# Selector products spread the last batch's softmax inverses, and the last output projection moves ahead of the second batch's turn and router

## The chip, the cores and the metric

The kernel runs on one NeuronCore of a Trainium2 chip. The core has TensorE (PE in the profile: matmuls and weight loads), VectorE (DVE), ScalarE (ACT), GpSimd (POOL) and SyncE (SP, which here only issues transfers). Each engine takes its own instructions in order, and they meet at semaphores. Sixteen DMA engines carry the transfers that SP, ACT and POOL issue. The metric is the device time of one execution in microseconds (us); less is better.

## The reference, cut to what matters

```python
x = x + attention(layernorm(x))          # x is 4 x 1024 x 256; 16 heads of 16; causal softmax
    # probs = softmax(scores); ctx = probs @ v; return ctx @ W_O
x = x + experts(layernorm(x))            # 8 experts, the best two per token
    # logits = xf @ Wr / temp; topw, topi = top_k(logits, 2); topw = softmax(topw)
    # h = xf @ W1[e] + b1[e]; a, g = split(h); y = (a * silu(g)) @ W2[e] + b2[e]
    # out += y * (weight of expert e for this token)
```

## The kernel before, in words

The program is one launch with three stages. Projections (to about 60 us) and attention (to about 590 us) come first. Attention leaves, for each of four batches of 1024 tokens, the unnormalised context of all heads (`ctx` in device memory) and the softmax denominators (`den`).

The second stage is the **route** (class `Route`). For each batch b it does these steps; those of batch 0, and batch 1 up to its projection, run inside attention's last part, the rest from 590 us to 672 us in the code of `Route.sync`, `.gpsimd`, `.vector`, `.scalar` and `.tensor`, one method for each engine, whose order is written out by hand:

- **Inverse.** SP loads the denominators as a 128 x 128 tile (`load_den`); `invert` on DVE takes reciprocals into `inv_den`. Before the change SP stores that tile to device memory (`store_inverse`) and reads it back twice, each value copied to the 16 rows of its head (`load_scale`), as `c_scale`.
- **Scale and project.** SP loads the context (`load_heads`); `scale_heads` on DVE multiplies it by `c_scale` in four pieces; `project` on PE multiplies by W_O, 32 matmuls of 256 columns in four steps t.
- **Residual.** SP loads the batch's x into one of two buffers, `x2[b % 2]` (`load_x`); `residual` on DVE adds the projection, and takes statistics (`statistics`, `moments`). SP stores the sum (`store_x2`).
- **Normalise.** ACT takes a root (`root`), DVE makes rstd and shift from it (`shift`), and `normalise` on ACT writes eight normalised pieces into `first_row[b % 2]`. After the fourth, sixth and eighth piece and once more, `normalise(1)` and `normalise(2)` also copy a transposed piece out of a PSUM bank (`evacuate`), and wait for it if PE has not made it yet. Each two pieces add one to the semaphore `xn_ok`.
- **Turn and router.** `turn` on PE transposes two pieces (t = 0..3), `router` multiplies the transposed pieces by Wr (8 columns). `choose` on DVE picks two experts for each token, `counts` on PE and `slots` on DVE give each its row number.
- **Scatter.** POOL writes the rows to `slot_rows` in device memory by indirect transfers, eight for the first choice and eight for the second (`scatter`, L1253).

Two rules of the code matter below. A load of x into a buffer waits until the batch that used it is normalised:

```python
sp.wait_ge(self.xn_ok, (b - 1) * PAIRS)        # in load_x, for b >= 2
```

and `normalise(b)` for b >= 2 waits until the rows of batch b - 2, which lie in the same `first_row` buffer, have been written out:

```python
act.wait_ge(self.first_in_slot[b % 2], 16 * BT * (b // 2))
```

The third stage, the **experts** (from 672 us), takes 71 tiles of 128 rows. For a tile ACT reads its level (which batches' rows it needs) and its row number from tables that `full_tiles` and `tables` on DVE have written, and starts the load (`load`); PE transposes the tile, ACT and DVE split it into a high and a low part (`rows_high`, `rows_rest`), and PE does the up and down products.

Of the kernel before, what the change touches and what calls it, by code (L numbers as in the profile page):

```python
# [13 lines left out]
F32 = mybir.dt.float32  # L14
# [3 lines left out]
ALU = mybir.AluOpType  # L18
# [3 lines left out]
P = 128  # L22
# [926 lines left out]
class Route:  # L949


    def __init__(self, nc, life, early, freed, low, bias, banks, dram, x, w_o, w_r, temp, b_dram, weights, loaded,
# [15 lines left out]
        self.heads = freed("c_heads", [P, DC, SEQ])  # L968
        self.x2 = [freed("c_x2_0", [P, BT, D])]
# [22 lines left out]
        self.tile_f = early.beside("c_den_in0", "r_tile_f", [P, TABLE])  # L992
        self.stats = early("c_stats", [P, BT, 6])
# [55 lines left out]
        self.scale_in_ok = sem("c_scale_in_ok")  # L1049
        self.heads_ok = sem("c_heads_ok")  # L1050
# [26 lines left out]
        self.tables_ok = sem("r_tables_ok")  # L1077

# [32 lines left out]

    def load_heads(self, sp, b):
# [3 lines left out]
        sp.dma_start(self.heads[:], context[b * D:(b + 1) * D, :].rearrange("(c p) n -> p c n", p=P)).then_inc(  # L1116
            self.heads_in_ok, 16)
# [178 lines left out]
    def vector(self, dve):  # L1296
# [22 lines left out]

        def residual(b):  # L1320
# [12 lines left out]
            last = statistics(b, PAIRS - 1)  # L1333
            then(last)

# [109 lines left out]
        def full_tiles():  # L1445
# [4 lines left out]
            for n, (filled, count) in enumerate(((self.filled_two[:], self.full_two[:]),  # L1450
# [12 lines left out]
                                           scalar=self.full_two[0:1, 0:1], in1=level[:], op0=ALU.is_ge, op1=ALU.add)  # L1463
# [5 lines left out]
        def tables():  # L1469
# [17 lines left out]
            then(nc.vector.tensor_reduce(tile_f[:], passed[:], AX.X, ALU.add))  # L1487

# [13 lines left out]
            then(nc.vector.tensor_scalar(self.fresh[:], same[:], -16.0, 16.0, ALU.mult, ALU.add))  # L1502
            then(nc.vector.tensor_tensor(passed[:], passed[:],
                                         self.jump[:].unsqueeze(1).to_broadcast([P, TABLE, SEGMENTS]),
                                         ALU.mult))
            then(nc.vector.tensor_reduce(tile_f[:], passed[:], AX.X, ALU.add))
            then(nc.vector.tensor_tensor(same[:], self.row_of_tile[:], tile_f[0:1, :], ALU.add))
            nc.vector.tensor_scalar(self.tile_row[:], same[:], float(EXPERTS * REGION), None,
                                    ALU.min).then_inc(self.tables_ok, 1)
# [45 lines left out]
    def scalar(self, act):  # L1555
# [34 lines left out]
        normalise(1, True)  # L1590
        self.exponent(act, 1)
        root(2)
# [27 lines left out]
    def project(self, pe, b, t):  # L1620
# [9 lines left out]
        for i in range(2):  # L1630
            for c in range(DC):
                last = self.nc.tensor.matmul(self.project_bank(b, t)[:, i * D:(i + 1) * D],  # L1632
                                             self.heads[:, c, (2 * t + i) * P:(2 * t + i + 1) * P],
# [51 lines left out]

    def tensor(self, pe):
# [3 lines left out]
        for t in range(PAIRS):  # L1690
            self.project(pe, 2, t)
        for t in range(PAIRS + 1):
# [5 lines left out]
        for t in range(PAIRS):  # L1698
            self.project(pe, 3, t)
# [15 lines left out]
def expert_phase(nc, block, life, route, weights, dram, room, banks, bias, loaded, out):  # L1715
# [214 lines left out]
    def _(act):  # L1930
        def load(n, c):

            act.wait_ge(y_ok, n + 1)
            level = act.value_load(entry(route.tile_level, n), min_val=1, max_val=3)
            act.wait_ge(landed, level)
# [42 lines left out]
        act.wait_ge(route.tables_ok, 1)  # L1978
        route.rows_written(act, BATCH - 2)
        route.tokens_written(act)  # L1980
        for n in range(AHEAD):
            load(n, n)
        rows_high(0, 0)
# [5 lines left out]
    def _(pe):  # L1989
# [79 lines left out]
        pe.sem_inc(y_ps_ok, 1)  # L2069
        pe.wait_ge(route.tables_ok, 1)  # L2070
        rows_turned(0, 0)
# [64 lines left out]
```

## Time and profile before

| | |
|---|---|
| time, median of 3 runs | 1050.59 us (1050.54 to 1053.52) |
| the profiled execution | 1052.46 us, of which its span is 1050.5 us |
| busy over the span | PE 958.5 us (91%), DVE 783.3 us (75%), ACT 554.9 us (53%), POOL 506.4 us (48%) |
| granted TensorE clock, mean | 0.939 of full speed |

The shares of busy time are averages over three unlike stages, and do not say what the route costs. The route is read from the chain of waits and the timeline between 590 and 672 us; all times there are counted from the span's start.

### The profile page before, as it was taken

What the parts mean: (1) busy time and instruction counts of PE and PEld (TensorE: products, weight loads), DVE (VectorE), ACT (ScalarE), POOL (GpSimd) and SP (SyncE); (2) the same over time, 40 slices, a digit from 0 to 9 for tenths busy, and PEclk for the clock granted to TensorE, in tenths of its full rate; (3) what the DMA queues carried; (4) which work ended last, traced back from release to release, by engine and by line L of the source; (5) the groups of instructions that cost most, each with busy time, mean ns of one, the idle gap of its engine ahead of it and who ended that gap; (6) DMA issues with size and microseconds to landing.
All of it is one profiled execution on the core that took longest, in us unless ns stands there. A gap on an engine that the chain in (4) does not pass through costs nothing.

```text
span 1050.5 us, 21901 instructions
## 1 busy us (share of the span) xinstructions
PE 958.5 (91%) x5804; PEld 574.3 (55%) x5805; DVE 783.3 (75%) x2291; ACT 554.9 (53%) x1202; POOL 506.4 (48%) x972
## 2 busy tenths in 40 slices
PE   4999899999999999999989945399999999999993
PEld 2443243333333333333345545288788888888883
DVE  3775999999999999999966466477666666676762
ACT  1555077777777777777753624144334334434431
POOL 5655435666666666666533655542222323233232
PEclk9999589999999999999998965699999999999997
DMA  3779966594868867643455588643545375333332
GB/s 98 231 249 238 214 132 152 93 272 94 263 148 218 254 157 206 149 92 69 112 142 177 186 234 303 209 124 57 131 127 135 50 201 144 55 50 56 54 50 35
DMA packets 107729, 156.53 MB, mean 149 GB/s; under 512 B 26944, under 2 KB 82240, under 8 KB 105088
## 3 DMA queue, kind: packets, MB, share of 16 engines
q1 hardware_dynamic: 83696, 128.03, 45.3%
q0 software_dynamic: 13296, 17.77, 10.0%
q10 hardware_dynamic: 10656, 9.78, 3.5%
q8 instruction: 35, 0.57, 0.2%
q14 instruction: 46, 0.38, 0.1%
HBM read 90.46 MB, written 64.69 MB: 148 GB/s over the span
## 4 chain that ended last, share of the span: by engine, by line
PE 78%; DVE 8%; DMA 6%; ACT 3%; issue 2%; POOL 1%; ACTq 1%; DVEq 0%; SPq 0%; POOLq 0%
PE bank L860 13%; PE bank L881 13%; PE bank L842 13%; PE bank L2020 6%; PE bank L2022 5%; PE bank L2021 5%; DMA e_rows<-slot_rows 3%; PE bank L2050 3%; PE bank L2052 3%; PE bank L2051 3%; PE bank L2034 3%; PE bank L1632 2%; DVE a_xn L314 2%; PE a_ckv L363 2%; PE bank L1996 1%
## 5 line engine op out<-in xcount | busy, mean ns | idle before, releaser
L816 ACT ACTIVATE b_prob<-bank 128x512 f32<-128x512 f32 (+3 forms) x768 | 311.7, 507 | 78.5 <-PE bank L860 77.8
L842 PE MATMUL bank<-b_k_st,b_q_st 96*128 96x512 bf16 (+3 forms) x768 | 255.6, 346 | 5.5 <-DVE b_neg_max L770 1.7
L770 DVE CUSTOM_DVE_ANT_0 bank<-bank,b_mask_max 128x256 f32<-128x256 f32 (+3 forms) x512 | 241.4, 509 | 22.1 <-PE bank L842 22.1
L860 PE MATMUL bank<-b_q_st,b_k_st 99*128 99x512 bf16 (+3 forms) x768 | 242.1, 332 | 4.0 <-ACT b_prob L816 2.0
L726 POOL TENSOR_SCALAR_AFFINE_SELECT b_prob<-b_prob 128x128 f32<-128x128 f32 x512 | 146.0, 298 | 188.4 <-ACT b_prob L816 183.8
L1846 POOL DMA_INDIRECT out_dram<-e_y,e_token x71 | 110.5, 1556 | 242.2 <-issue 139.4
L773 DVE TENSOR_REDUCE b_neg_max<-bank 128x1 f32<-128x512 f32 x256 | 175.5, 686 | 13.2 <-PE bank L842 11.0
L881 PE MATMUL bank<-b_prob,b_v_aug 128*32 128x512 f32 (+3 forms) x1536 | 146.3, 500 | 0.0
L842 PEld LDWEIGHTS bank<-b_k_st,b_q_st 96*128 96x128 bf16 x768 | 75.8, 99 | 109.3 <-DVE b_neg_max L770 52.3
L860 PEld LDWEIGHTS bank<-b_q_st,b_k_st 99*128 99x128 bf16 x768 | 74.5, 98 | 106.0 <-ACT b_prob L816 79.0
L2020 PE MATMUL bank<-w_ring,e_rowsT_hi 128*128 x284 | 125.8, 443 | 4.1 <-DVE e_rowsT_lo L1871 2.4
L2022 PE MATMUL bank<-w_ring,e_rowsT_lo 128*128 x284 | 113.5, 400 | 0.0
L2021 PE MATMUL bank<-w_ring,e_rowsT_hi 128*128 x284 | 113.4, 399 | 0.0
L1949 ACT ACTIVATE e_gate<-e_g_sum 128x512 f32<-128x512 f32 x71 | 44.8, 631 | 128.4 <-DVE e_g_sum L1887 128.4
L1894 DVE TENSOR_TENSOR e_hidden<-e_hidden,e_gate 128x512 f32<-128x512 f32 x71 | 49.2, 693 | 55.5 <-ACT e_gate L1949 55.4
L2050 PE MATMUL bank<-w_ring,e_hiddenT_hi 128*128 x284 | 80.3, 283 | 4.6 <-DVE e_hiddenT_lo L1900 4.6
L2052 PE MATMUL bank<-w_ring,e_hiddenT_lo 128*128 x284 | 80.7, 284 | 0.0
L2051 PE MATMUL bank<-w_ring,e_hiddenT_hi 128*128 x284 | 80.2, 282 | 0.0
L881 PEld LDWEIGHTS bank<-b_prob,b_v_aug 128*32 128x32 f32 x1536 | 40.5, 110 | 71.7 <-issue 52.0
L1945 ACT ACTIVATE e_rowsT_hi<-bank 128x256 fp32r<-128x256 f32 x72 | 27.7, 385 | 96.4 <-PE bank L1996 77.7
L527 POOL TENSOR_TENSOR w_ring<-w_raw,w_ring 128x256 fp32r<-128x256 f32 x96 | 70.0, 729 | 8.1
L770 DVE DVE_READ_ACCUMULATOR2_ANT b_neg_max<- 128x1 f32 x512 | 72.7, 142 | 0.0
(203 smaller groups left out, 1469.4 us busy)
## 6 DMA issues: line engine op xcount, KB each, us to landing
w_parts<-w_ring SPq DMA_DIRECT2D x10, 1536.0 KB, 7.3
w_ring<-w_parts SPq DMA_DIRECT2D x10, 1024.0 KB, 7.7
e_rows<-slot_rows ACTq DMA_DIRECT2D x74, 129.0 KB, 2.1
w_raw<-in_L_ffn_W SPq DMA_DIRECT2D x8, 1024.0 KB, 5.7
ctx_cols<-b_ctx_out SPq DMA_DIRECT2D x16, 512.0 KB
q_parts<-a_part_q SPq DMA_DIRECT2D x8, 768.0 KB, 4.0
k_parts<-a_part_k SPq DMA_DIRECT2D x8, 768.0 KB, 4.8
b_q_st<-q_parts SPq DMA_DIRECT2D x16, 384.0 KB, 5.1
```

The lines of the kernel that those rows point to most:

```text
L726: nc.gpsimd.affine_select(out=prob[n % NP][:, 0:P], in_=prob[n % NP][:, 0:P], compare_op=ALU.is_ge, fill=0.0, base=0, pattern=[[1, P]], ch ...
L770: nc.vector.tensor_tensor_reduce(scores, scores, mask_max[:, HALF - width:HALF], -1.0, -MASKED, ALU.add, ALU.min, to).then_inc(max_done, 1)
L773: nc.vector.tensor_reduce(to, scores, AX.X, ALU.max, negate=True).then_inc(max_done, 1)
L816: nc.scalar.activation(prob[n % NP][:, 0:width], prob_ps[n % NS][:, 0:width], ACT.Exp, scale=SCALE).then_inc(prob_ok, 1)
L842: nc.tensor.matmul(out[:, 0:width], q_st[g % RING][0:STACK, h, i * P:(i + 1) * P], k_st[g % RING][0:STACK, h, half * HALF:half * HALF + wi ...
L860: nc.tensor.matmul(prob_ps[n % NS][:, 0:width], k_st[g % RING][0:MAXROWS, h, j * P:(j + 1) * P], q_st[g % RING][0:MAXROWS, h, q0:q0 + widt ...
L881: mm = nc.tensor.matmul(acc_ps[32 * h:32 * h + 2 * HD, first:first + width], v_aug[g % 2][:, j, h, :, :].rearrange("p r s -> p (r s)"), pr ...
L2020: nc.tensor.matmul(out_ps[:], x_hi[:, chunk], moving(slot, 0, at, FF), start=(d == 0), stop=False)
L2021: nc.tensor.matmul(out_ps[:], x_hi[:, chunk], moving(slot, 1, at, FF), start=False, stop=False)
L2022: last = nc.tensor.matmul(out_ps[:], x_lo[:, chunk], moving(slot, 0, at, FF), start=False, stop=(d == DC - 1))
L2050: nc.tensor.matmul(y_ps[c % 2], h_hi[:, chunk], moving(slot, 0, at, D), start=(f == 0), stop=False)
L2052: last = nc.tensor.matmul(y_ps[c % 2], h_lo[:, chunk], moving(slot, 0, at, D), start=False, stop=(f == FC - 1))
```

## The change

Three things change.

1. For the last batch (b = 3) the inverses are no longer stored and read back. DVE builds a tile of zeros and ones from the identity (`select_heads`, one copy of 128 x 2048), and PE multiplies it with `inv_den` (`spread_inverse`, 16 matmuls of 128 columns), which puts each inverse on the 16 partitions of its head, in four PSUM banks. DVE multiplies the context from there (`scale_last_heads`). The context of batch 3 gets a buffer of its own in the space of `w_raw`, so that its load waits for no projection.
2. PE does `project(3)` before `turn(1)` and `router(1)`. DVE does the last batch's scaling and residual, `shift(2)` and `moments(3)` before `choose(1)` and `slots(1)`. ACT does `root(2)` before `exponent(1)`.
3. At the start of the experts, `tables` writes the row numbers before the expert numbers; ACT reads the first three levels ahead, and `rows_high(0)` stands after the second load instead of the third; PE transposes the first tile before it waits for the tables.

```diff
     def load_heads(self, sp, b):
-        if b:
+        if 0 < b < BATCH - 1:
             sp.wait_ge(self.proj_ok, b * PAIRS)
...
         self.load_den(sp, 3)
-        self.store_inverse(sp, 3)
-        self.load_scale(sp, 3)
         self.load_heads(sp, 3)
         self.load_x(sp, 3)
+        sp.wait_ge(self.x_in_ok[1], 32)
         self.store_x2(sp, 2)
...
                 if b == 2 and t == 1:
+                    select_heads()
                     self.invert(dve, 3)
...
+        def select_heads():
+
+            dve.wait_ge(self.pv_ok, TOTAL)
+            columns = self.ident[:].rearrange("p (h t) -> p t h", t=BT).unsqueeze(3)
+            nc.vector.tensor_copy(self.selectors.rearrange("p t (h d) -> p t h d", d=HD),
+                                  columns.to_broadcast([P, BT, HEADS, HD])).then_inc(self.selectors_ok, 1)
...
         moments(2)
+        scale_last_heads()
+        residual(3)
+        shift(2)
+        dve.wait_ge(self.shift_ok, 2)
+        moments(3)
         choose(1)
         slots(1)
         filled_by_two()
-        scale_heads(3)
-        shift(2)
-        residual(3)
-        moments(3)
         shift(3)
...
+        root(2)
         self.exponent(act, 1)
-        root(2)
         copy(1)
         normalise(2, True)
...
+    def spread_inverse(self, pe, k):
+
+        c = k % DC
+        if k == 0:
+            pe.wait_ge(self.selectors_ok, 1)
+            pe.wait_ge(self.inv_den_ok, BATCH)
+        pe.wait_ge(self.x2_ok, 2 * PAIRS + k + 1)
+        for i in range(CHUNK // P):
+            block = k // DC * (CHUNK // P) + i
+            last = self.nc.tensor.matmul(self.wide[k][:, i * P:(i + 1) * P], self.selectors[:, block, c * P:(c + 1) * P],
+                                         self.inv_den[:], start=True, stop=True)
+        last.then_inc(self.spread_ok, 1)
...
             self.project(pe, 2, t)
+        for k in range(SCALES):
+            self.spread_inverse(pe, k)
+        for t in range(PAIRS):
+            self.project(pe, 3, t)
         for t in range(PAIRS + 1):
             if t < PAIRS:
                 self.turn(pe, 1, t)
...
         self.counts(pe, 1)
-        for t in range(PAIRS):
-            self.project(pe, 3, t)
...
         for n in range(AHEAD):
-            load(n, n)
-        rows_high(0, 0)
+            load(n, n, levels[n])
+            if n == 1:
+                rows_high(0, 0)
```

On PE, behind the branch that ends attention, the program before stood so (`c_wo,c_heads` is a projection, `m_ident,c_first_row` a turn, `c_wr,c_xnT` a router, `r_chosen` the counts):

```order
L1632 MATMUL bank<-c_wo,c_heads 128x256 x16
L1645 MATMUL bank<-m_ident,c_first_row_704 128x128 x8
L1661 MATMUL bank<-c_wr,c_xnT_693 128x8 x4
...
L1669 MATMUL bank<-r_chosen,r_before 128x64
L1670 MATMUL bank<-r_chosen,r_ones 128x64
L1632 MATMUL bank<-c_wo,c_heads 128x256 x16
L1645 MATMUL bank<-m_ident,c_first_row_703 128x128 x8
```

The same place now (`c_inv_den,w_raw` is the spreading, `c_wo,w_raw` the projection of batch 3):

```order
L1661 MATMUL bank<-c_wo,c_heads 128x256 x16
L1724 MATMUL bank<-c_inv_den,w_raw 128x128 x16
L1661 MATMUL bank<-c_wo,w_raw 128x256 x16
L1674 MATMUL bank<-m_ident,c_first_row_704 128x128 x8
L1690 MATMUL bank<-c_wr,c_xnT_693 128x8 x4
...
L1698 MATMUL bank<-r_chosen,r_before 128x64
L1699 MATMUL bank<-r_chosen,r_ones 128x64
L1674 MATMUL bank<-m_ident,c_first_row_703 128x128 x8
```

The projection of batch 3 has moved from behind the counts of batch 1 to ahead of its first turn.

On SP, at the same point, the transfers before and their waits (`c_x_1_699` is the x of batch 3):

```order
L1094 DMA c_den_in_716<-ctx_dens 128x128 [waits c_inv_den_ok]
L1099 DMA ctx_invs<-c_inv_den 128x128 [waits c_inv_den_ok]
L1109 DMA c_scale<-ctx_invs 128x1x1024 [waits c_heads_ok,c_inv_den_st]
L1109 DMA c_scale<-ctx_invs 128x1x1024
L1116 DMA c_heads<-ctx_cols 128x2x1024 [waits c_proj_ok]
L1125 DMA c_x_1_699<-in_L_attn_x 128x8x256 [waits c_xn_ok,c_x2_st1]
L1130 DMA out_dram<-c_x_0_697 128x8x256 [waits c_x2_ok]
```

And now:

```order
L1101 DMA c_den_in_716<-ctx_dens 128x128 [waits c_inv_den_ok]
L1126 DMA w_raw<-ctx_cols 128x2x1024
L1135 DMA c_x_1_699<-in_L_attn_x 128x8x256 [waits c_xn_ok,c_x2_st1]
L1140 DMA out_dram<-c_x_0_697 128x8x256 [waits c_x2_ok,c_x_in_ok1]
```

Three transfers of the inverses are gone, the context's load waits for nothing, and the load of x waits for the same two semaphores as before.

On ACT, around the normalising of batches 1 and 2 (704 and 703 are the two row buffers, `r_power` is the exponent, `c_second_row` the copy), the program now:

```order
L1614 ACTIVATE c_xnT_695<-bank 128x512 [waits c_xnT_ps_ok]
L1593 ACTIVATE c_root<-c_inv_var 128x8 [waits c_inv_var_ok]
L1577 ACT_TABLE_LOAD
L1577 ACTIVATE r_power<-r_gap 128x8 [waits r_gap_ok]
L1588 ACTIVATE c_second_row_68<-c_first_row_704 128x8x256
L1603 ACTIVATE c_first_row_703<-c_x_0_697,c_shift,c_rstd 128x256 [waits r_second_in_slot,r_first_in_slot0,c_shift_ok]
...
L1603 ACTIVATE c_first_row_704<-c_x_1_699,c_shift,c_rstd 128x256 [waits r_first_in_slot1,c_shift_ok]
```

Only the root has moved, ahead of the exponent; the two normalisings wait for what they waited for before.

## Rows read from the trace of the kernel before

**Rows 1.** The chain of waits, 590 to 675 us: start, duration, what.

```profile
594.45 3.10 DMA c_den_in<-ctx_dens
...
602.25 14.65 DMA c_heads<-ctx_cols
616.92 1.30 DVE c_heads L1317 x2
618.27 9.41 PE bank L1632 x32
...
628.16 0.61 ACT c_xnT L1585
...
633.68 4.04 ACT c_first_row L1574 x8
...
666.59 0.39 ACTq L1938
...
671.18 0.39 ACT e_rowsT_hi L1945
...
672.43 0.79 PE bank L2020
```

**Rows 2.** Timeline of PE and ACT, batch 2's projection and batch 1's normalising.

```profile
590.53 7.15 PE L1632 MATMUL bank<-c_wo,c_heads 128*128 128x256 f32 x32 [0.76 <-issue]
...
598.14 0.60 ACT L1585 ACTIVATE c_xnT<-bank 128x512 f32<-128x512 f32 x1 [3.05 <-PE bank L1645]
...
600.10 1.08 ACT L1574 ACTIVATE c_first_row<-c_x,c_shift,c_rstd 128x256 f32<-128x256 f32 x2
```

**Rows 3.** Timeline of DVE, `shift(1)` (first, last of 5), `residual(2)`, `moments(2)`.

```profile
591.98 0.17 DVE L1374 TENSOR_TENSOR c_newton<-c_root 128x8 f32<-128x8 f32 x1 [5.83 <-ACT c_root L1564]
...
592.79 0.19 DVE L1381 SCALAR_TENSOR_TENSOR c_shift<-c_mv,c_rstd 128x8 f32<-128x8 f32 x1
...
594.86 0.75 DVE L1339 BATCH_NORM_STATS2 c_stats<-c_x 128x6 f32<-128x256 f32 x2
...
598.44 0.63 DVE L1327 TENSOR_TENSOR c_x<-c_x,bank 128x512 f32<-128x512 f32 x1
...
601.67 0.64 DVE L1344 BATCH_NORM_AGGREGATE c_mv<-c_stats 128x2 f32<-128x6 f32 x8
...
602.55 0.20 DVE L1350 RECIPROCAL c_inv_var<-c_var_eps 128x8 f32<-128x8 f32 x1
```

**Rows 4.** DVE groups by shape, 586 to 665 us: busy us, mean ns.

```profile
L1484 DVE TENSOR_TENSOR r_passed<-r_tile_index,r_tiles_end 128x666 f32<-128x666 f32 x1 | 0.9, 853 | 0.0
...
L1476 DVE TENSOR_REDUCE r_tiles<-r_passed 128x8 f32<-128x256 f32 x1 | 0.6, 607 | 0.0
```

**Rows 5.** PE in stretches: stretch, length, busy, granted clock, DMA share, GB/s.

```profile
602.50:603.00 0.50, 0.50 (x4) 0.50 0.36 98
```

**Rows 6.** The four loads of x, 1 MB each (line 1125).

```profile
DMA to landing us min/median/max: 6.0/12.4/18.1
```

**Rows 7.** Timeline of DVE, POOL and SP: batch 1 from `choose` to its rows landed.

```profile
604.79 0.28 DVE L1387 TENSOR_SCALAR r_logits<-bank,c_inv_temp 128x64 f32<-128x64 f32 x1 [2.04 <-PE bank L1661]
...
621.27 0.96 POOL L1253 DMA_INDIRECT slot_rows<-c_first_row,r_slot  x1 [0.30 <-issue]
...
631.71 0.96 POOL L1253 DMA_INDIRECT slot_rows<-c_second_row,r_slot  x1 [0.30 <-issue]
...
635.31 8.38 SPq L1188 DMA_DIRECT2D m_b<-in_L_ffn_b  x16
```

**Rows 8.** Timeline of DVE and PE: the tables, and the first tile's transposition.

```profile
660.43 0.30 DVE L1489 TENSOR_SCALAR r_same<-r_tile_f 1x74 f32<-1x74 f32 x1
...
662.39 0.85 DVE L1503 TENSOR_TENSOR r_passed<-r_passed,r_jump 128x666 f32<-128x666 f32 x1
...
664.41 0.19 DVE L1508 TENSOR_SCALAR m_tile_row<-r_same 1x74 int32<-1x74 f32 x1
...
669.40 0.66 PE L1996 MATMUL bank<-m_ident,e_rows 128*128 128x128 f32 x2 [16.76 <-DMA e_rows<-slot_rows]
```

More of the change, by code:

```diff
@@ L1049, in __init__ @@
         self.scale_in_ok = sem("c_scale_in_ok")
+        self.spread_ok = sem("c_spread_ok")
+        self.selectors_ok = sem("c_selectors_ok")
         self.heads_ok = sem("c_heads_ok")
@@ L1077, in __init__ @@
         self.tables_ok = sem("r_tables_ok")
+        self.tile_row_ok = sem("r_tile_row_ok")
+        self.level_ok = sem("r_level_ok")
     def follow(self, turn_bank, prob_sc_ok, prob_ok, pv_ok, max_done, rows_ok, v_aug_ok, acc_out, ctx_st):
@@ L1110, in load_scale, with heads_of @@
                 self.scale_in_ok, 16)
+    def heads_of(self, b):
+        return self.heads[:] if b < BATCH - 1 else self.last_heads
     def load_heads(self, sp, b):
-        if b:
+        if 0 < b < BATCH - 1:
             sp.wait_ge(self.proj_ok, b * PAIRS)
         context = self.dram["ctx"].rearrange("g (q s) n -> s (g q) n", s=2)[0]
-        sp.dma_start(self.heads[:], context[b * D:(b + 1) * D, :].rearrange("(c p) n -> p c n", p=P)).then_inc(
+        sp.dma_start(self.heads_of(b), context[b * D:(b + 1) * D, :].rearrange("(c p) n -> p c n", p=P)).then_inc(
             self.heads_in_ok, 16)
@@ L1318, in scale_heads, with scale_last_heads @@
                                         self.scale[:, k % DC, half], ALU.mult).then_inc(self.heads_ok, 1)
+        def scale_last_heads():
+            heads = self.last_heads
+            dve.wait_ge(self.heads_in_ok, 16 * BATCH)
+            for k in range(SCALES):
+                dve.wait_ge(self.spread_ok, k + 1)
+                half = slice(k // DC * CHUNK, (k // DC + 1) * CHUNK)
+                nc.vector.tensor_tensor(heads[:, k % DC, half], heads[:, k % DC, half], self.wide[k][:],
+                                        ALU.mult).then_inc(self.heads_ok, 1)
         def residual(b):
@@ L1487, in tables @@
             then(nc.vector.tensor_reduce(tile_f[:], passed[:], AX.X, ALU.add))
+            then(nc.vector.tensor_tensor(passed[:], passed[:],
+                                         self.jump[:].unsqueeze(1).to_broadcast([P, TABLE, SEGMENTS]),
+                                         ALU.mult))
+            then(nc.vector.tensor_reduce(self.jumped, passed[0:1], AX.X, ALU.add))
+            then(nc.vector.tensor_tensor(same[:], self.row_of_tile[:], self.jumped, ALU.add))
+            then(nc.vector.tensor_scalar(self.tile_row[:], same[:], float(EXPERTS * REGION), None, ALU.min))
+            dve.sem_inc(self.tile_row_ok, 1)
             then(nc.vector.tensor_scalar(same[:], tile_f[0:1, :], 0.0, 2.0, ALU.is_equal, ALU.mult))
@@ L1501, in tables @@
             then(nc.vector.tensor_scalar(same[:, 1:TABLE], same[:, 1:TABLE], 1.0, None, ALU.mult))
[L1502 to L1509, printed above, removed]
+            nc.vector.tensor_scalar(self.fresh[:], same[:], -16.0, 16.0, ALU.mult, ALU.add).then_inc(self.tables_ok, 1)
             dve.wait_ge(self.tables_ok, 1)
@@ L1691, in tensor @@
             self.project(pe, 2, t)
+        for k in range(SCALES):
+            self.spread_inverse(pe, k)
+        for t in range(PAIRS):
+            self.project(pe, 3, t)
         for t in range(PAIRS + 1):
@@ L1930, in _, with level_of, load @@
     def _(act):
-        def load(n, c):
+        def level_of(n):
+            return act.value_load(entry(route.tile_level, n), min_val=1, max_val=3)
+        def load(n, c, level=None):
             act.wait_ge(y_ok, n + 1)
-            level = act.value_load(entry(route.tile_level, n), min_val=1, max_val=3)
-            act.wait_ge(landed, level)
+            act.wait_ge(landed, level_of(n) if level is None else level)
             act.sem_inc(load_turn, 1)
@@ L1976, in step @@
                 silu(n, c)
-        act.wait_ge(route.tables_ok, 1)
+        act.wait_ge(route.level_ok, 1)
+        levels = [level_of(n) for n in range(AHEAD)]
         route.rows_written(act, BATCH - 2)
         route.tokens_written(act)
+        act.wait_ge(route.tile_row_ok, 1)
         for n in range(AHEAD):
-            load(n, n)
-        rows_high(0, 0)
+            load(n, n, levels[n])
+            if n == 1:
+                rows_high(0, 0)
         steps(act, step)
```

10 lines of the change are left out of this document (7 added, 3 removed).

## The prediction, made before the change was run

> **What bounds the kernel now.** I read the chain of waits first, because the page's shares mix three stages. Between attention's end and the experts' first product it names a single path [rows 1]: the denominators land at 597.55 (594.45 + 3.10), the inverses go out and come back, the context of batch 3 lands only at 616.90 (602.25 + 14.65), DVE scales it, PE projects it from 618.27 to 627.68, ACT then evacuates batch 2's turn (628.16), normalises batch 3 from 633.68, and PE starts the first expert product at 672.43. The change aims at the 14.65 us transfer. So the question is not whether that wait goes (it does), but what the reordered engines wait for next. For this I read the timelines of ACT, DVE and POOL over the same stretch [rows 2, 3, 7] and followed every semaphore wait in the new order.
>
> **The front half, which gains.** I carry the profiled execution's times forward.
>
> - Selectors. `select_heads` begins when the first statistics of `residual(2)` end, 595.61 [rows 3]. No row shows this copy of 2048 elements. The 666-element operation with a broadcast operand takes 853 ns; at its 1.28 ns an element the copy would take 2.6 us. From below I take a copy that ends before the denominators land at 597.55 and costs nothing; from above the 256-element reduction with a strided operand, 607 ns or 2.4 ns an element [rows 4], which makes 4.9 us. The copy broadcasts along its innermost dimension, as the 853 ns operation does; part of that row is a fixed cost, so I take 2.3 us. It ends at 597.9, `invert` and all behind it on DVE slide by 0.4 us (bounds 0 to 3.0).
> - The statistics of batch 2 then end (602.55 + 0.20 before) at 603.2. The 16 spreading products run meanwhile: the last needs the last addition of `residual(2)` and is done near 601.5.
> - The context's load, now issued near 594.9, should take what a megabyte takes on a quiet queue, 6.0 us [rows 6], and lands near 601, so DVE is the later one.
> - The multiplications start at 603.2, against 616.92: 13.7 us earlier. After two of them (1.35 us, 616.92 to 618.27) PE starts `project(3)` at 604.5.
> - The projection takes 9.41 us when PE has to warm up [rows 1] and 7.15 us at full clock [rows 2]. Before, the granted clock had fallen to 0.50 (1.2 of 2.4 GHz) by 602.50, 4.8 us after the dense products of batch 2 ended at 597.68, although turns and routers ran in between [rows 2, 5]. Now the spreading runs there. I take 9.41 us: the projection ends at 613.9, where it ended at 627.68.
>
> **Where the gain is lost.** `turn(1)` now stands behind this projection on PE. ACT reaches its first `evacuate` of batch 1 near 595 and waits, and half of `normalise(1)` is queued behind that wait. Before, the evacuation began at 598.14 and the last piece ended at 601.18, 3.04 us later [rows 2]. Now it begins 0.48 us after the projection (as 628.16 after 627.68 [rows 1]), at 614.4, and batch 1 is normalised at 617.4. Only then may SP issue the load of batch 3's x, whose buffer batch 1 was using. Quiet, that takes 6.0 us (of four such loads the median is 12.4 [rows 6]): it lands at 623.4. DVE sits in `residual(3)` until then, with all of `choose(1)` behind it. From there:
>
> - `residual(3)`: the first two additions as the one at 598.44 (1.26), statistics (0.75), and the stretch 598.44 to 601.67 (3.23) [rows 3], 5.2 us: 628.6.
> - `shift(2)` 1.0 us (591.98 to 592.98), `moments(3)` 1.1 us (601.67 to 602.75): 630.7. `choose(1)` starts here, against 604.79 [rows 7]: 25.9 us later. Before, it and `slots(1)` lay inside the wait for the context; now nothing covers them.
>
> **What decides.** Two paths lead on from `choose(1)` to `normalise(3)`, which the experts' start follows at a fixed distance.
>
> - POOL. From `choose(1)` to the last indirect transfer of batch 1's first rows took 16.48 us (604.79 to 621.27). From the last transfer of the second rows to SP's next act, which waits for them, took 3.60 us (631.71 to 635.31) [rows 7]. So the first rows have landed 20.1 us after `choose(1)`: 650.8. `normalise(3)` writes into the buffer they are read from and waits for this. Before, they had landed near 624.9, and `normalise(3)` at 633.68 had 8.8 us to spare.
> - ACT and PE. Exponent, copy and then `normalise(2)` follow `choose(1)` on ACT. An estimate from the timeline: exponent, copy and four pieces 8.1 us, the evacuations with PE at half clock 7.0, table load, root and `shift(3)` 2.6; that makes 648.4, ahead of POOL's path by 2.4 us. Should this path take over, it costs its excess only.
>
> So `normalise(3)` starts at 650.8 instead of 633.68 [rows 1], 17.1 us later, and the rest of the route in its unchanged order with it.
>
> **The tables, which gain.** Seven small table rows (660.43 to 662.39) leave the way to the row numbers: 1.96 us. Between the row numbers (664.60) and the first load (666.59) two reads stood on ACT and one remains: half of 1.99, 1.0 us [rows 1, 8]. `rows_high` began 4.59 us after that first load because two more loads were issued ahead of it; now it needs the load (2.81 us to PE's transposition at 669.40) and the transposition (0.66), 3.47 us: 1.1 us [rows 1, 8]. Together 4.0 us. The tables' end, which PE now awaits after the transposition, does not move and lies ahead of it.
>
> **The sum.** +17.1 - 4.0 = +13.1 us at the first expert product. The experts keep their order and I see nothing in them that absorbs it. The profiled execution took 1052.46 us, 1.96 more than its span and 1.87 more than the median of the three runs; 1052.46 + 13.1 = 1065.6, and on the median 1050.59 + 13.1 = **1063.7**.
>
> **Two rules beside the rows.** The row for x's load is 6.0 us. The Trainium skill, DMA: Bandwidth & Descriptors, section "Anatomy of one DMA — SWDGE (gpsimd) path", fits a transfer as 2.0 us and its bytes over 436 GB/s; that is for another issuing path, and an estimate from it is 4.4 us for this megabyte, which would make the time 1062.1. The row stands, since it is this load. For the selector copy the Trainium skill, VectorE: DVE Perf Modes, section "Mode 2×_2P — use both read ports for one tensor", lets a single-source copy in SBUF give two fp32 results a cycle; an estimate at 0.96 GHz is 1.1 us, the copy would be done ahead of the denominators, and the sum would lose its 0.4 us. No row before shows such a copy.
>
> **The rivals.**
>
> - *The other side: faster.* If x of batch 3 were there early, `choose(1)` would not be held. The point that decides: `normalise(3)` may be late by 4.0 us, what the tables give, so `choose(1)` must start by 633.68 + 4.0 - 20.1 = 617.6. At 613.6 or sooner nothing is lost, and the time is 1050.59 - 4.0 = 1046.6. For it speaks that the context really comes 13.7 us sooner. Against it: the load of x needs `xn_ok` at 8, and its last two counts stand behind evacuations that need `turn(1)`, now behind the projection. 4 in 100.
> - *x is in time, but POOL's path still binds.* With x there, `residual(3)` follows the projection, and `shift(2)` and `moments(3)` hold `choose(1)` until the router of batch 1 is done, 6.65 us after the first evacuation (604.79 - 598.14 [rows 2, 7]), near 621.0; rows landed 641.1, 7.4 late, less 4.0: 1054.0. The same evidence is against it. 3 in 100.
> - *The change does not do what it says.* The context might land as late as before, 14.65 us after its issue [rows 1], at 609.5. The multiplications would start 6.3 us later than I have them: 1070. The three transfers that crowded it are gone, so this is the forecast's upper part, not a case of its own. For no change in the time `normalise(3)` would have to be 1 to 7 us late; I see no mechanism for that but the one above. 3 in 100 for that.
> - *The biases become the bound.* SP loads them when batch 1's second rows have landed, 30.5 us after `choose(1)` (635.31 - 604.79 [rows 7]): 661.2. DVE needs them for the first tile near 685. They would have to take over 24 us; then the time is 1064 plus the excess, about 1068. 5 in 100.
>
> **How the numbers follow.** My forecast, late x and then POOL's path, has 85 in 100. Its bounds: below, the projection at full clock -2.3, the copy hidden -0.4, the halved term of the tables up to -1.0, so 1060; above, a slow copy +2.6, the load of x at its median 12.4 instead of 6.0, +6.4, so 1070 with either the larger or the smaller and half of the other. I put 1 in 10 above that. The early-x rivals lie below with 7 in 100; the range reaches toward them to 1058, since no row shows the new order's waits, and stops there. About 0.3% (3 us) is what a measurement of this kernel tells from no change. Faster by more: 0.04; within: 0.03; slower: 0.93.
>
> **What would show it.** Right: SP's load of batch 3's x at about 617 and landing about 623; DVE idle before the first addition of `residual(3)`, ended by that load; `choose(1)` near 631; `normalise(3)` near 651, released by POOL's rows; the first expert product near 685.5. Wrong: x loaded near 603, `choose(1)` before 618, a projection ending before 612 or after 617, a `normalise(3)` that waits for DVE's shift and not for rows, or expert tiles that take up the delay.

## The result, and the profile after

| | before | after |
|---|---|---|
| time, median | 1050.62 us (1049.89 to 1053.52, 8 runs) | 1067.09 us (1064.56 to 1069.76, 8 runs) |
| ratio, 95% interval | | 1.0155 [1.0139, 1.0171] |
| a second series | 1050.81 us (19 runs) | 1068.15 us (5 runs), 1.0166 [1.0142, 1.0190] |
| the profiled execution | 1052.46 us, span 1050.5 | 1067.01 us, span 1065.3 |

The change costs 16.5 us (17.3 in the second series); the forecast was 13.1, 1063.7 in a range of 1058 to 1070.

Line numbers have moved by up to 50. Before the two profiles can be laid side by side, one row of each, from ACT's timeline, is needed: the last eviction of attention, before and then after.

```profile
589.83 0.60 ACT L788 ACTIVATE b_ctx_out<-bank 128x512 f32<-128x512 f32 x1 [2.40 <-PE bank L881]
```

```profile
591.75 0.60 ACT L788 ACTIVATE b_ctx_out<-bank 128x512 f32<-128x512 f32 x1 [2.40 <-PE bank L881]
```

Attention ended 1.92 us later in the profile of after, in code that no edit touches. Of the fourteen profiles of this study, five end it at 589.8 to 590.5 (the kernel before twice, and three with changed code), nine at 591.7 to 592.2 (the kernel after twice, and seven others). So the changed route can run with either end; but no kernel was profiled with both, and whether the program or the single execution decides stays open. Times are compared below as distances behind this eviction ("behind attention"), which leaves this difference out.

DVE's timeline after (start, duration, engine, line, what, and in brackets the idle time ahead and what ended it):

```profile
597.44 1.21 DVE L1360 COPY w_raw<-m_ident 128x2048 f32<-128x2048 f32 x1
598.57 0.95 DVE L1303 RECIPROCAL c_inv_den<-c_den_in 128x128 f32<-128x128 f32 x1
...
603.53 0.20 DVE L1377 RECIPROCAL c_inv_var<-c_var_eps 128x8 f32<-128x8 f32 x1
604.02 2.48 DVE L1336 TENSOR_TENSOR w_raw<-w_raw,bank 128x512 f32<-128x512 f32 x4 [0.28 <-DMA w_raw<-ctx_cols]
621.91 1.28 DVE L1346 TENSOR_TENSOR c_x<-c_x,bank 128x512 f32<-128x512 f32 x2 [15.41 <-DMA c_x<-in_L_attn_x]
...
629.05 0.23 DVE L1414 TENSOR_SCALAR r_logits<-bank,c_inv_temp 128x64 f32<-128x64 f32 x1
```

The same stretch of PE, ACT and SP:

```profile
599.62 3.81 PE L1724 MATMUL bank<-c_inv_den,w_raw 128*128 128x128 f32 x32
605.36 7.17 PE L1661 MATMUL bank<-c_wo,w_raw 128*128 128x256 f32 x32 [1.93 <-DVE w_raw L1336]
612.37 1.04 PE L1674 MATMUL bank<-m_ident,c_first_row 128*128 128x128 f32 x8
```

```profile
613.01 0.60 ACT L1614 ACTIVATE c_xnT<-bank 128x512 f32<-128x512 f32 x1 [16.02 <-PE bank L1674]
...
614.96 1.08 ACT L1603 ACTIVATE c_first_row<-c_x,c_shift,c_rstd 128x256 f32<-128x256 f32 x2
```

```profile
596.11 0.44 SPq L1126 DMA_DIRECT2D w_raw<-ctx_cols  x1
616.12 0.38 SPq L1135 DMA_DIRECT2D c_x<-in_L_attn_x  x1
...
658.86 10.02 SPq L1197 DMA_DIRECT2D m_b<-in_L_ffn_b  x16
```

Read them as one chain. The scaling starts at 604.02 where it started at 616.92 [rows 1], so the wait at which the change aims is gone but for 0.28 us. ACT idles 16.02 us for the turn behind the projection, where it had idled 3.05 [rows 2]. SP issues the load of x only at 616.12, and DVE idles 15.41 us for it, its largest wait of the stretch; `choose(1)` follows at 629.05 (604.79 [rows 7]). The chain of waits then runs through POOL, and from 674 us through the first tile:

```profile
645.49 2.83 DMA slot_rows<-c_first_row,r_slot
648.41 4.04 ACT c_first_row L1603 x8
```

```profile
680.50 6.07 DMA e_rows<-slot_rows
...
686.62 0.70 PE bank L2045 x2
...
687.34 0.39 ACT e_rowsT_hi L1991
...
688.60 0.79 PE bank L2069
```

`normalise(3)` starts when POOL's rows have landed, 648.41 against 633.68 [rows 1]: 12.8 us later behind attention. The first tile takes 6.07 us to land; before it was issued at 666.59 and turned at 669.40, 2.81 us later [rows 1, 8]. The first expert product stands 96.85 us behind attention, against 82.60 (672.43 - 589.83): 14.25 later.

Windows of the profile after explain two sizes, that of the projection and that of the first tile's landing (stretch, length, busy PE, PEld, DVE, ACT, POOL, then granted clock, DMA share, GB/s):

```profile
604.00:608.00 4.00, 2.64 (x12) 2.36 (x13) 2.48 (x4) 0.00 (x0) 0.00 (x0) 1.00 0.06 21
...
612.00:616.00 4.00, 3.75 (x31) 3.34 (x29) 0.00 (x0) 2.99 (x7) 0.00 (x0) 1.00 0.00 0
```

```profile
660.00:670.00 10.00, 3.28 (x17) 3.03 (x16) 6.06 (x32) 2.42 (x3) 7.75 (x10) 0.50 1.00 282
670.00:680.00 10.00, 0.00 (x0) 0.00 (x0) 8.24 (x28) 0.00 (x0) 7.71 (x8) 0.50 1.01 348
680.00:690.00 10.00, 2.09 (x5) 1.46 (x6) 0.42 (x1) 0.39 (x1) 6.47 (x9) 0.50 0.82 276
```

The clock stays at 1.00 through the projection (before the change it had fallen to 0.50 ahead of it [rows 5]). The DMA engines are full from 660 to 680, and still busy for 0.82 of the next 10 us, in which the first tile is fetched (680.50 to 686.57).

### The profile page after: what moved, and what is told of

It is laid out like the page before. It is cut to its first block, busy times and chain, and to the rows that moved or that the text cites. A ratio compares the mean times of both kernels' runs of the same rounds, so it can differ in the third digit from the quotient of the medians.

```text
span 1065.3 us, 21965 instructions
## 1 busy us (share of the span) xinstructions
PE 966.0 (91%) x5836; PEld 581.3 (55%) x5837; DVE 784.3 (74%) x2292; ACT 555.5 (52%) x1202; POOL 508.1 (48%) x972
## 4 chain that ended last, share of the span: by engine, by line
PE 76%; DVE 8%; DMA 6%; ACT 3%; POOL 3%; issue 3%; ACTq 1%; DVEq 0%; SPq 0%; POOLq 0%
PE bank L860 13%; PE bank L881 13%; PE bank L842 12%; PE bank L2069 6%; PE bank L2071 5%; PE bank L2070 5%; DMA e_rows<-slot_rows 3%; PE bank L2099 3%; PE bank L2101 3%; PE bank L2100 3%; PE bank L2083 3%; PE bank L1661 2%; DVE a_xn L314 2%; POOL slot_rows L1262 2%; DVE bank L770 2%
```

## The experiments

All places are us behind attention, worked out from the timelines; "lands" is from the first load's issue to the first transposition; the ninth tile is ACT's ninth `rows_high`. Times are medians, with the ratio to the kernel before on the same chip.

| kernel | choose(1) | normalise(3) | first load | lands | first product | ninth tile | time, ratio |
|---|---|---|---|---|---|---|---|
| before | 14.96 | 43.85 | 76.76 | 2.81 | 82.60 | 120.24 | |
| before, again | 14.53 | 44.31 | 77.21 | 2.61 | 83.20 | 120.70 | 1049.68, one run |
| after | 37.30 | 56.66 | 88.75 | 6.12 | 96.85 | 135.56 | 1067.09, 1.0155 |
| after, again | 37.10 | 56.07 | 88.22 | 6.52 | 97.30 | 135.58 | 1068.15, 1.0166 |
| x in its own buffer | 28.27 | 47.45 | 79.40 | 3.99 | 85.37 | 124.92 | 1055.71, 1.0055 |
| part 2 undone | 14.73 | 37.48 | 69.50 | 2.62 | 74.10 | 113.19 | 1045.31, 0.9948 |
| part 3 alone | 14.79 | 43.50 | 75.71 | 3.04 | 80.78 | 120.30 | 1049.11, 0.9984 |
| part 3 alone, count early | 14.88 | 43.72 | 73.64 | 2.54 | 78.15 | 117.48 | 1048.94, 0.9983 |
| part 3 alone, biases twice | 14.69 | 43.64 | 79.49 | 6.86 | 94.84 | 132.99 | 1065.14, 1.0132 |
| after, count early | 36.65 | 55.61 | 85.57 | 7.10 | 94.65 | 133.75 | 1065.28, 1.0147 |
| after, biases early | 36.65 | 55.98 | 88.10 | 2.81 | 92.89 | 131.65 | 1067.17, 1.0167 |
| part 2 undone, count early | 14.74 | 37.47 | 67.39 | 3.69 | 73.06 | 115.58 | 1044.70, 0.9946 |
| the same, copy early | 14.66 | 37.47 | 67.48 | 2.41 | 71.86 | 113.22 | 1045.68, 0.9955 |
| the same, biases early too | 14.75 | 37.48 | 67.23 | 2.53 | 71.74 | 112.81 | 1045.08, 0.9951 |

**Is it the load of x?** The theory is the prediction's: x comes late and holds `choose(1)`.

```diff
-        self.same = freed.beside("c_heads", "r_same", [1, TABLE])
+        self.same = self.scale[0:1, 1, 0:TABLE]
...
+    def x2_of(self, b):
+        return self.x2[b % 2] if b < BATCH - 1 else self.heads[:].rearrange("p c n -> p (c n)").rearrange(
+            "p (t d) -> p t d", t=BT)
...
+        if b == BATCH - 1:
+            sp.wait_ge(self.proj_ok, b * PAIRS)
-        if b >= 2:
+        elif b >= 2:
```

> The changed kernel, but the x of batch 3 is loaded into the buffer of the earlier contexts, free since the projection of batch 2, so its load no longer waits until batch 1 is normalised. Theory (the loss is the load of x, which holds all of choose(1) behind residual(3)): residual(3) starts with the projection near 606, shift(2) then waits for the root after batch 1's last piece (616.0 in the changed kernel), and choose(1) starts near 619.6 instead of 629.05, 9.4 us earlier; normalise(3) near 639 and the time near 1057.6 us, still about 7 us above the kernel before, since choose(1) remains behind the projection, batch 1's router and shift(2). Rival A (the load only fills time in which DVE would wait for the router and root anyway): choose(1) near 629, time 1067 us. Rival B (the whole loss is this load): 1050 us or less.

Measured: 1055.71 us, ratio 1.0055 [1.0034, 1.0076]. Rows of DVE and of ACT in this run:

```profile
609.73 1.28 DVE L1352 TENSOR_TENSOR c_heads<-c_heads,bank 128x512 f32<-128x512 f32 x2 [2.87 <-DMA c_heads<-in_L_attn_x]
...
619.95 0.23 DVE L1420 TENSOR_SCALAR r_logits<-bank,c_inv_temp 128x64 f32<-128x64 f32 x1
```

```profile
639.13 4.04 ACT L1609 ACTIVATE c_first_row<-c_heads,c_shift,c_rstd 128x256 f32<-128x256 f32 x8 [3.09 <-DMA slot_rows<-c_first_row,r_slot]
```

The wait for x fell from 15.41 to 2.87 us, `choose(1)` came at 619.95 (619.6 expected), and 11.4 us of the 16.5 are gone by the medians (10.5 by the ratios). Both rivals fall. `normalise(3)` still waits for POOL's rows, 3.6 us later than before, since `choose(1)` still stands behind the projection.

**Is it the order, and do the selector products gain?**

```diff
+        choose(1)
+        slots(1)
+        filled_by_two()
         scale_last_heads()
-        residual(3)
         shift(2)
-        dve.wait_ge(self.shift_ok, 2)
+        residual(3)
         moments(3)
-        choose(1)
...
         self.counts(pe, 1)
+        for k in range(SCALES):
+            self.spread_inverse(pe, k)
+        for t in range(PAIRS):
+            self.project(pe, 3, t)
```

> The changed kernel with part 2 of the change undone: projection of batch 3 behind counts(1), DVE's choose(1) and slots(1) ahead of the scaling, root(2) behind the exponent; the spreading products stand just ahead of the projection. Selector products and the new start of the experts stay. Theory (the order costs everything, the selector products gain): DVE scales from 612.8, when slots(1) and the fill counts end, so the projection starts near 614.1 instead of 618.27, normalise(3) near 629.5 instead of 633.68, still behind batch 1's first rows (landed near 624.9); another 1.7 us come from the experts' start, so 1044.7 us. Rival A (the spreading products and the selector copy cost on PE and DVE what the transfer cost): the projection no earlier than 618, time 1049 to 1051 us. Rival B (the experts' start gives the 4.0 us of the prediction): 1042.4 us.

Measured: 1045.31 us, 0.9948 [0.9928, 0.9969]; against after that is 2.0% (1 - 0.9948/1.0155), or 21.8 us by the medians. So the order alone costs everything, and with the old order the selector products gain: this kernel is faster than both, and by 0.0036 of the time (3.8 us by the medians) than the one with part 3 alone, which is the next run. The projection began 24.40 us behind attention, where it had begun at 28.44, 4.0 earlier (4.2 expected). `normalise(3)` gained 6.4, as the projection was also short. First its row and two windows, then the projection of the kernel with part 3 alone, where the context still lands late:

```profile
616.52 7.07 PE L1660 MATMUL bank<-c_wo,w_raw 128*128 128x256 f32 x32
```

```profile
606.00:610.00 4.00, 0.81 (x4) 0.72 (x4) 2.73 (x13) 0.12 (x1) 0.00 (x0) 0.50 0.74 226
...
618.00:622.00 4.00, 4.00 (x20) 3.51 (x20) 2.44 (x7) 2.08 (x4) 2.88 (x3) 1.00 0.28 99
```

```profile
619.70 9.93 PE L1660 MATMUL bank<-c_wo,c_heads 128*128 128x256 f32 x32 [8.63 <-DVE c_heads L1327]
```

The clock had fallen to 0.50 in both (with part 3 alone it was still 0.50 from 622 to 624 us); here the spreading products ran just ahead of the projection and the clock was back at 1.00 by 618 us.

**What do the tables give?** Part 3 alone on the kernel before, and beside it with the count `y_ok`, for which ACT's first load waits, given by SP ahead of the tables (the tables' scratch row `r_same` moves to another space for that):

```diff
     def _(dve):
-        dve.sem_inc(y_ok, B)
...
     def _(sp):
+        sp.sem_inc(y_ok, B)
         sp.sem_inc(landed, 1)
```

> The kernel before with part 3 of the change alone (row numbers ahead of expert numbers, levels read ahead, rows_high(0) one load earlier, first transposition ahead of the wait for the tables). The prediction counted -4.0 us for this part. Theory (the first load still waits for a count that DVE gives only after all tables, and only later steps gain): the first load 1.4 us behind the tables' end instead of 1.99 (-0.6), transposition to first up product 1.98 us instead of 3.03 (-1.05): -1.7 us, 1048.9 us. The prediction's own count: 1046.6 us. Rival (this part itself lengthens the landing of the first tile to 6 us, as in the changed kernel): 1052 us or more.

> The run before this one in the list (part 3 alone), and beside it SP instead of DVE gives the count for which ACT's first load waits, so that the row numbers written early can be used at once; the scratch row of the tables moves to the space of the spread inverses. Theory (that count, given behind all tables, swallows the 2.0 us that the row numbers gained): the first load another 2.0 us earlier, 1046.9 us, 3.7 us faster than before and near the prediction's 4.0. Rival (the row and level reads or the landing of the tile decide, not the count): as the run before it, 1048.9 us.

Measured: 1049.11 us, 0.9984 [0.9968, 1.0000], and 1048.94 us, 0.9983 [0.9967, 0.9999]. The row number and the first load, part 3 alone and then with the early count:

```profile
664.26 0.20 DVE L1521 TENSOR_SCALAR m_tile_row<-r_same 1x74 int32<-1x74 f32 x1
...
667.83 1.64 ACTq L1981 DMA_DIRECT2D e_rows<-slot_rows  x2
```

```profile
664.17 0.20 DVE L1521 TENSOR_SCALAR m_tile_row<-c_scale 1x74 int32<-1x74 f32 x1
665.49 1.56 ACTq L1980 DMA_DIRECT2D e_rows<-slot_rows  x2
```

Part 3 alone gains 1.7 us by the ratio, with an interval from 0 to 3.4 (1.7 expected). The prediction's 4.0 us lie outside it, and the rival falls too, as the tile landed in 3.04 us. The place of the first load is as the second theory has it: 3.57 us from row number to load, 1.32 with the count early. DVE gives this count behind all its tables, so row numbers written early were of no use. The time did not follow: the early count gained 2.6 us at the first product and 2.8 at the ninth tile, and 0.2 in the medians. In the two profiles the gain does reach the end: from the ninth tile on they take 338.4 and 338.5 us. The two intervals leave some 2.4 us of doubt in the difference of the two times, so whether the gain is lost in the other executions or only hidden is not settled.

**Do the late biases crowd the first tile?** Three runs: the count early in the kernel after; part 3 alone with the 16 bias loads made twice; and the kernel after with the biases of experts 3 to 7, which share no space, loaded ahead of SP's wait. The edit of the first is the one above; of the second, and then of the third:

```diff
         sp.wait_ge(self.second_in_slot, 16 * BT * 2)
+        for e in range(EXPERTS):
+            for n in range(2):
+                sp.dma_start(self.bias[n][:, e, :], b_dram[n][e:e + 1, :].to_broadcast(
+                    [P, b_dram[n].shape[1]])).then_inc(self.once, 16)
+        sp.wait_ge(self.once, 16 * 2 * EXPERTS)
         for e in range(EXPERTS):
```

```diff
+        for e in range(3, EXPERTS):
+            for n in range(2):
+                sp.dma_start(self.bias[n][:, e, :], b_dram[n][e:e + 1, :].to_broadcast(
+                    [P, b_dram[n].shape[1]])).then_inc(self.loaded, 16)
         sp.wait_ge(self.second_in_slot, 16 * BT * 2)
-        for e in range(EXPERTS):
+        for e in range(3):
```

> The changed kernel in which SP instead of DVE gives the count that ACT's first load waits for, ahead of the tables, as in the run with part 3 alone where the first load came 2.25 us sooner. Theory (the bias loads, 24 us later in the changed kernel, fill the DMA engines until 684 us and decide when the first tile lands): first load near 678.3, but it lands near 686 still, first expert product within 1 us of 688.6, time 1067 us. Rival (a landing of 6.07 us counts from the issue): first product near 686.4, time 1065 us.

> Part 3 alone, with the 16 bias loads made twice, one round after the other, which keeps the DMA engines full over the landing of the first tile (from 637 to about 677 us instead of 657). Theory (the crowded DMA engines, not the place of the load, made the first tile of the changed kernel land in 6.07 us): first load near 667.8, landing in 5 to 6.5 us instead of 3.0, first expert product 2 to 3.5 us later than 672.9; of that the time shows between 1 and 3 us, 1050 to 1052. Rival (landing depends on something else, as the rows still being scattered): landing 3.0 us, time 1049.1.

> The changed kernel, but the biases of experts 3 to 7 (3.1 of 5 MB), whose space no other tile shares, are loaded before SP waits for batch 1's second rows; only those of experts 0 to 2 stay behind that wait. Theory (the late bias loads crowd the DMA engines while the first tile lands, 6.1 us instead of 2.8): landing near 3 us, first expert product about 93.7 us behind attention's end instead of 96.85, and 2 to 3 us of time gained against the changed kernel: 1064 to 1065 us. Rival (the landing is long for another reason, as the rows still being scattered, or the gain is lost behind the first product): landing 6 us, or an earlier product with the time still at 1067.

Measured: 1065.28 us, 1.0147 [1.0125, 1.0169]; 1065.14 us, 1.0132 [1.0106, 1.0158]; 1067.17 us, 1.0167 [1.0142, 1.0191]. The first tile landed in 7.10, 6.86 and 2.81 us. The last of the three, its first tile and its DMA share while the tables run:

```profile
678.56 1.63 ACTq L1988 DMA_DIRECT2D e_rows<-slot_rows  x2
...
681.37 0.69 PE L2049 MATMUL bank<-m_ident,e_rows 128*128 128x128 f32 x2 [16.13 <-DMA e_rows<-slot_rows]
```

```profile
670.00:680.00 10.00, 0.00 (x0) 0.00 (x0) 6.52 (x19) 0.00 (x0) 7.58 (x8) 0.50 0.29 96
```

With a share of 0.29 instead of 1.01 the landing is 2.81 us again; doubling the loads where it was 3.04 makes it 6.86. That the biases crowd the first tile is shown from both sides. In the kernel after with the early count, 1.0 us of the 3.2 that the load gained went back into the landing, and 2.2 remained at the first product. The theory of that run allowed 1 us there, and its rival's numbers are the ones that came (2.2 us, and 1065 in the time): the crowding lengthens the landing, but does not alone fix when the tile lands. The doubled loads cost 14.1 us at the first product, not 2 to 3.5, for another reason, on DVE's timeline of that run:

```profile
686.20 0.42 DVE L1918 TENSOR_TENSOR e_rowsT_lo<-bank,e_rowsT_hi 128x256 fp32r<-128x256 f32 x1 [19.55 <-DMA m_b<-in_L_ffn_b]
```

There the biases themselves are the bound. The first load was also issued 3.8 us later than with part 3 alone (79.49 against 75.71), for which no row here shows a cause. With the biases early the first product came 4.0 us sooner than in the kernel after (3.2 expected) and the ninth tile 3.9. This profiled execution, whose attention also ended 1.3 us earlier, took 1062.48 us, but the other four took 1066.66 to 1069.52, and the ratio is that of after. What becomes of the 3.9 us in those is not settled.

**What takes a gain back behind the first product?** Part 2 undone with the count early; then also ACT's copy for the second scatter moved up; then also the biases early.

```diff
             if n == 1:
                 rows_high(0, 0)
+                route.last_copy(act)
...
-            if c == 0:
-                route.last_copy(act)
```

> Part 2 undone (selector products and part 3 stay), and SP gives the count for ACT's first load ahead of the tables. Theory (behind the first product the experts wait for the last rows that POOL scatters: the seventh tile's load was issued 5.2 us after POOL's last transfer with part 2 undone, and 5.4 us with part 3 alone and the early count): first product 2.2 us earlier, near 664, but the seventh tile where it was, time 1045.3 us as with part 2 undone. Rival (the first product sets the end): 1043.1 us.

> Part 2 undone with the early count for the first load, and ACT's copy of batch 3's rows for the second scatter stands ahead of the third tile's load instead of behind the fourth's (SP also waits for the tables before it reads where they end). Theory (the experts wait for POOL's last rows, and these for that copy, which ended at 672.8 while POOL had nothing to do from 669.4 to 673.6): POOL's last transfer starts near 679.1 instead of 682.9, the seventh tile comes 3 to 4 us earlier than without it, time 1041 to 1042.5 us. Rival (the copy only delays the third tile's load by 1.9 us, and the experts' pace decides): 1044.7 us or more.

> The same with the biases of experts 3 to 7 loaded early. Theory (once POOL's rows and the bias crowd are both out of the way, the first product sets the end): first tile lands in under 3.7 us, first product 0.5 to 1 us earlier than without the early biases, time 0 to 1 us below the kernel with the copy alone, near 1041. Rival (bias loads in the route's middle delay the scattered rows or batch 3's sum): 1042 us or more.

Measured: 1044.70 us, 0.9946 [0.9925, 0.9967]; 1045.68 us, 0.9955 [0.9939, 0.9970]; 1045.08 us, 0.9951 [0.9935, 0.9968]. None differs from part 2 undone by more than its interval. In the first the 1.0 us gained at the first product had become 2.4 lost at the ninth tile (115.58 against 113.19). The second does not bear out its theory, that the experts wait for POOL's last rows: POOL's last transfer came at 676.89, 86.7 us behind attention instead of 90.8, yet the ninth tile (113.22) stood only where part 2 undone had it, and the time stayed, as the rival had it. In the third the biases early changed little (first product 71.74 against 71.86). Rows of ACT, SP and PE of the second, and its DMA share:

```profile
671.23 0.34 ACTq L1983 DMA_DIRECT2D e_rows<-slot_rows  x1
```

```profile
669.31 2.50 SPq L547 DMA_DIRECT2D w_ring<-w_parts  x4
```

```profile
681.75 0.69 PE L2043 MATMUL bank<-m_ident,e_rows 128*128 128x128 f32 x2 [4.05 <-DMA e_rows<-slot_rows]
```

```profile
672.00:676.00 4.00, 4.00 (x27) 3.56 (x26) 3.42 (x7) 1.81 (x4) 3.08 (x4) 1.00 0.96 318
676.00:680.00 4.00, 1.70 (x9) 1.07 (x7) 1.51 (x4) 0.60 (x1) 1.55 (x2) 1.00 1.02 399
```

The fifth tile, issued at 671.23, is turned only at 681.75: SP's four weight loads are issued from 669.31, the DMA engines are full from 672 to 680, and PE waits. In the kernel before those loads were issued at 673.62, and the fourth tile took 7.5 us (677.13 to 684.65). That the weight loads take back what the first tiles gain is read from these rows; no run moved them by themselves.

**How much differs from execution to execution?**

> The kernel before, unchanged, profiled a second time. In the first profile attention ended at 589.83 us and the stretch from the ninth tile of the experts to the end took 340.4 us; in the profiles of all five kernels run so far attention ended at 591.7 to 592.1 and that stretch took 338.0 to 338.5. Theory (both belong to that one execution): attention ends near 592, the last stretch takes near 338.3, and first expert product and ninth tile stand 82.6 and 120.2 us behind attention's end, as in the first profile. Rival (the changed code itself makes attention later and the experts faster): 589.8 and 340.4 again.

> The changed kernel, unchanged, profiled and timed a second time beside the others. Expected: 1066 to 1067 us, 15.5 to 16.5 above the kernel before; normalise(3) 56.7 us behind attention's end as in its first profile (before 43.9), first tile landing near 6 us, first expert product 96.9 us behind attention's end (before 82.6 and 83.2). If the first product stands within 1 us of that while the time differs, what lies behind the first product differs from execution to execution.

Measured: 1049.68 us in the one run of before; 1068.15 us, 1.0166 [1.0142, 1.0190], for after. The second profile of before has attention's end at 590.14, as the rival had it and not the theory, and a last stretch, from the ninth tile on, of 336.8 us instead of 340.4, which neither named. After has attention's end at 591.70 and last stretches of 338.0 and 339.4. So attention's end repeated in both kernels, and the last stretch differs by 3.6 us in the same code; in the other ten profiles it takes 338.0 to 338.9, whatever was gained or lost ahead of it. The places of the route repeat within 0.7 us.

## Why the prediction came near, step by step

The mechanism was as forecast: the wait for the context goes, x comes late behind `normalise(1)`, `choose(1)` behind it, and `normalise(3)` waits for POOL's rows. That the size came near is in part luck: two terms were off in opposite directions.

- **The front half, which gains: mis-sized.** The copy took 1.21 us, not 2.3. The Trainium skill, VectorE: DVE Perf Modes, section "Mode 2×_2P — use both read ports for one tensor", has a single-source fp32 copy in SBUF give two results a cycle; the prediction's estimate from it was 1.1 us, and the trace is near that. The scaling started 12.27 us behind attention (13.37 forecast). It waited 0.28 us for the context, which took 7.9 us from its issue and not 6.0, so "DVE is the later one" missed in this profile; in the second the context took 6.5 us and DVE did not wait. The projection took 7.17 us, not 9.41: of the two rows that the prediction had, it took the wrong one, since the clock stayed at 1.00 over the spreading products. The prediction names a projection that ends before 612 as a sign of being wrong. It ended at 612.53, which is 610.6 if attention's 1.92 us are taken off: this term's size was missed, while the waits behind it came as told.
- **Where the gain is lost: right.** Batch 1's last piece, the load of x and its landing came in the order given; the load took 5.77 us (6.0 forecast), and `residual(3)` to `shift(2)` took 5.13 (5.2). The 4.4 us for this load, an estimate from the Trainium skill, DMA: Bandwidth & Descriptors, section "Anatomy of one DMA — SWDGE (gpsimd) path", are 1.4 us short; that fit is stated for another issuing path.
- **What decides: right, smaller.** `choose(1)` 37.30 behind attention (40.87 forecast), rows landed 19.4 us later (20.1). `normalise(3)` is 12.8 us late (11.8 by the second profiles), not 17.1; 2.2 of the difference is the projection, 1.1 the scaling, 0.7 the rows, 0.2 the load.
- **The tables, which gain: wrong.** From `normalise(3)` to the first product the prediction counted -4.0; it is +1.4 (40.19 against 38.75; +2.3 by the second profiles). The row numbers did come 1.96 us earlier in the tables, as forecast (2.2 behind `normalise(3)`), and from the turn to the product it takes 1.98 us instead of 3.03 (1.1 forecast). The step that failed is that the load follows the row number ("one remains: half of 1.99"): it waits for `y_ok`, given behind all tables, and is 1.37 us further from the row number than before. And the load's 2.81 us was carried over from a time with few transfers to one with full DMA engines: +3.3.
- **The sum.** 12.8 + 1.4 = 14.2 at the first product, against 13.1: errors of -4.3 and +5.4. At the ninth tile it is 15.3 (14.9), and in the medians 16.5 to 17.3. In the two pairs of profiles attention ends 1.9 and 1.6 us later after the change, which is about the size of the rest; that the unprofiled executions have it too is not shown.
- **The experts, "nothing in them that absorbs it".** True of this loss: 14.2 us at the first product were 15.3 at the ninth tile. For gains it is open. Some were gone by the ninth tile (part 2 undone, count and copy early: 2.2 us at the first product, none there), others stood there and did not show in the medians (part 3 alone, count early).
- **The rivals.** That x in time leaves POOL's path binding was put at 1054.0; the run that brings x early measured 1055.71, with that mechanism. Here too two errors met: `normalise(3)` was 3.6 us late and not 7.4, and the tables did not give their 4.0. That biases become the bound did not happen in the kernel after, whose first tile comes behind them, but it does with the loads made twice: there the tile was turned at 678.52, and DVE waited for the biases until 686.20. The Trainium skill's rule on the copy gave the better term, 0.4 us of the sum.

## What to carry to other kernels

When an engine's order is changed to hide one wait, follow each buffer that the moved work frees: here the next wait was not the transfer removed but a load whose buffer came free behind work now queued later. A table made earlier is worth nothing until every wait of its reader is looked up, the plain counts too. And take a transfer's duration from the time at which it will run, not the one at which it ran: moving other loads by some 22 us doubled it.

## What the runs showed of the hardware

- The clock, which had fallen to 0.50 before the last projection [rows 5], stayed at 1.00 when 3.81 us of small products stood ahead of it, with 1.93 us of idle between; the projection took 7.17 us instead of 9.41. In another order the clock had already fallen to 0.50, and was back at 1.00 by the end of the same products: 7.07 us against 9.93 without them.
- A copy of 2048 elements with a broadcast operand took 1.21 us, 0.59 ns an element, against 1.28 for the two-operand row [rows 4].
- The same 129 KB load of rows took 2.81 us where the DMA share ahead of it was 0.29, 6.1 to 7.1 where the bias loads kept the engines full, and 10.5 beside the weight loads.
- Attention, untouched by any edit, ended at 589.8 to 590.5 us in five profiles and at 591.7 to 592.2 in nine; what decides between them is open.
